# Attention mask of both pairs of heads added on VectorE instead of by identity products on TensorE

### Which function is being tuned?

```python
mask = (k <= q) & ((k < SINK) | (k >= q - WINDOW + 1))
scores = jnp.einsum('bhtd,bhsd->bhts', q, k_full) / np.sqrt(HEAD_DIM)
ms = jnp.where(mask, scores, floor)
row_max = jnp.max(ms, axis=-1, keepdims=True)
...
ex = jnp.exp(ms - row_max) * mask.astype(scores.dtype)
denom = jnp.maximum(jnp.sum(ex, axis=-1, keepdims=True), 1e-09)
return ex / denom
```

### What does the change do?

In `scores` the identity products of the pair `h` = 0 go, and so does TensorE's wait for the load of the mask; both pairs now make their two products for each head alike. In `row_max` VectorE adds the mask for both pairs, and the count of the semaphore between add and maximum follows.

```diff
             for j in (2 * h, 2 * h + 1):
...
                 window, sinks = score_cols(j)
-                if h:
-                    e.matmul(ph(j)[:, window], lhsT=q, rhs=keys(kv, 128 * qi, 384),
-                             start=True, stop=True)
-                    ins = e.matmul(ph(j)[:, sinks], lhsT=q, rhs=keys(kv, HALO + TOK, SINK),
-                                   start=True, stop=True)
-                    continue
                 e.matmul(ph(j)[:, window], lhsT=q, rhs=keys(kv, 128 * qi, 384),
-                         start=True, stop=False)
-                e.matmul(ph(j)[:, sinks], lhsT=q, rhs=keys(kv, HALO + TOK, SINK),
-                         start=False, stop=False)
-                if qi < 3:
-                    e.matmul(ph(j)[:, sinks], lhsT=idb, rhs=mkb[:, qi, 384:SC_N],
-                             start=False, stop=False)
-                    ins = e.matmul(ph(j)[:, window], lhsT=idb, rhs=mkb[:, qi, 0:384],
-                                   start=False, stop=True)
-                else:
-                    ins = e.matmul(edges(ph(j)[:, window]), lhsT=idb,
-                                   rhs=mke, start=False, stop=True)
+                         start=True, stop=True)
+                ins = e.matmul(ph(j)[:, sinks], lhsT=q, rhs=keys(kv, HALO + TOK, SINK),
+                               start=True, stop=True)
             ins.then_inc(sc_done, 1)
...
         def row_max(u, h):
             e.wait_ge(sc_done, 2 * u + h + 1)
-            if h:
-                qi = u % NQI
-                ...
-                e.wait_ge(mask_done, u + 1)
+            qi = u % NQI
+            if qi < 3:
+                sc = pair(h, 0, [[516, 2], [1, 384]])
+                e.tensor_add(sc, sc, mask_of(qi, 0, 384))
+                sc = pair(h, 384, [[128, 2], [1, 4]])
+                e.tensor_add(sc, sc, mask_of(qi, 384, SC_N)).then_inc(mask_done, 1)
+            else:
+                sc = pair(h, 0, [[516, 2], [256, 2], [1, 128]])
+                e.tensor_add(sc, sc, mke.unsqueeze(1).to_broadcast([128, 2, 2, 128])
+                             ).then_inc(mask_done, 1)
+            e.wait_ge(mask_done, 2 * u + h + 1)
             e.reduce_max(s_max[u % 2][:, 2 * h:2 * h + 2], pair(h, 0, [[512, 2], [1, SC_N]]),
                          AX.X, negate=True).then_inc(max_done, 1)
```

More of the change, by code:

```diff
@@ L535, in scores @@
                 e.wait_ge(v_done, NB)
-                e.wait_ge(mk_ld, 32)
             if u % 4 == 0 and h == 0:
```

### What does the profiler show before the change?

The page is one execution under the profiler, slowest core; times in us unless marked ns, Lnnn a source line. Parts: engine busy times, 40 slices in busy tenths (PEclk is TensorE's granted clock), DMA queues, the critical chain, the costliest instruction groups (busy, mean ns, idle before and its releaser), DMA issues.

```text
span 2664.3 us, 32381 instructions; the slowest of 8 cores (2636.6 to 2664.3 us)
## 1 busy us (share of the span) xinstructions
PE 2552.1 (96%) x12408; PEld 1183.8 (44%) x12408; DVE 662.2 (25%) x1350; ACT 451.5 (17%) x940; POOL 158.3 (6%) x301
## 2 busy tenths in 40 slices
PE   5999997949999999999999979999999999999998
PEld 2554543514444444444444434444444444444444
DVE  4527875834441111111110110121111111101111
ACT  3436664612111110011100000001100111000000
POOL 0000000000001000000000000000000000000000
PEclk9999998979999999999999989999999999999999
DMA  8607577587648644444449995664444444446660
GB/s 222 166 8 115 89 114 122 87 170 186 212 174 176 107 74 79 76 76 79 74 77 99 92 175 105 138 142 74 77 80 73 78 79 73 78 74 140 143 134 32
DMA packets 223734, 290.98 MB, mean 109 GB/s; under 512 B 160600, under 2 KB 160600, under 8 KB 217048
## 3 DMA queue, kind: packets, MB, share of 16 engines
q0 software_dynamic: 43584, 159.40, 36.5%
q1 hardware_dynamic: 180000, 129.51, 22.1%
HBM read 372.75 MB, written 37.75 MB: 154 GB/s over the span
## 4 chain that ended last, share of the span: by engine, by line
PE 86%; SPq 6%; DMA 5%; DVE 1%; issue 1%; ACT 0%; DVEq 0%; POOL 0%; ACTq 0%; POOLq 0%
PE pb L640 23%; PE pb L628 23%; PE pb L664 17%; PE pb L525 8%; PE pb L508 7%; SPq L405 5%; PE pb L466 2%; PE pb L480 2%; DMA pt<-pr 2%; DMA out<-osb 1%; SPq L368 1%; PE pb L575 1%; DMA wvt_sb<-wvt 1%; PE pb L553 1%; PE pb L546 1%
## 5 line engine op out<-in xcount | busy, mean ns | idle before, releaser
L640 PE MATMUL pb<-xn2T,wr 128*128 128x512 bf16 x2816 | 622.1, 379 | 1.6 <-DMA wr<-ut 1.6
L628 PE MATMUL pb<-xn2T,wr 128*128 128x512 bf16 x2816 | 622.1, 379 | 1.2 <-DVE x L706 1.2
L640 PEld LDWEIGHTS pb<-xn2T,wr 128*128 128x128 bf16 x2816 | 275.7, 98 | 333.9 <-issue 2.1
L628 PEld LDWEIGHTS pb<-xn2T,wr 128*128 128x128 bf16 x2816 | 275.3, 98 | 333.8 <-issue 1.6
L900 ACT ACTIVATE silu<-pb,gs_sb 128x512 f32<-128x512 f32 x176 | 121.0, 688 | 1410.6 <-PE pb L628 1410.6
L664 PE MATMUL pb<-wr,h_a 128*128 128x512 bf16 x1536 | 338.1, 383 | 17.2 <-DVE osb L790 15.2
L664 PE MATMUL pb<-wr,h_b 128*128 128x512 bf16 x1280 | 277.6, 379 | 0.0
L508 PE MATMUL pb<-xnT,wqb 128*128 128x512 bf16 x1024 | 241.4, 380 | 0.0
L664 PEld LDWEIGHTS pb<-wr,h_a 128*128 128x128 bf16 x1536 | 150.8, 98 | 203.5 <-issue 25.8
L525 PE MATMUL pb<-wot,ao 128*128 128x512 bf16 x1024 | 224.8, 381 | 0.3 <-ACT pr L865 0.2
L775 DVE SCALAR_TENSOR_TENSOR h_a<-pb,us_sb,silu 128x512 bf16<-128x512 f32 x96 | 72.1, 751 | 588.7 <-PE pb L640 588.7
(11 more groups left out here) (77 smaller groups left out, 1174.1 us busy)
## 6 DMA issues: line engine op xcount, KB each, us to landing
wr<-gt POOLq DMA_DIRECT2D x88, 512.0 KB, 5.1
wr<-ut POOLq DMA_DIRECT2D x88, 512.0 KB, 5.1
wr<-dnt POOLq DMA_DIRECT2D x88, 512.0 KB, 5.9
xb<-xo SPq DMA_DIRECT2D x16, 1024.0 KB, 10.7
x<-xo SPq DMA_DIRECT2D x16, 1024.0 KB, 6.0
x1spill<-x SPq DMA_DIRECT2D x16, 1024.0 KB, 4.7
x1r<-x1spill SPq DMA_DIRECT2D x64, 256.0 KB, 11.3
out<-osb SPq DMA_DIRECT2D x64, 256.0 KB, 9.2
```

Source lines behind the costliest of these rows:

```text
L628: ins = e.matmul(ph(4 * (i % 2) + grp), lhsT=wring[w % NSLOT][:, 128 * dc:128 * dc + 128], rhs=xn2T[grp][:, :, dc, :], start=(dc == 0), st ...
L640: ins = e.matmul(ph(4 * (i % 2) + 2 + grp), lhsT=wring[(w + 1) % NSLOT][:, 128 * dc:128 * dc + 128], rhs=xn2T[grp][:, :, dc, :], start=(dc ...
```

### How fast was the old version?

| what | value |
|---|---|
| time, median of 3 runs | 2666.37 us (2652.69 to 3126.3) |
| the profiled execution | 2665.84 us, span 2664.3 us on its slowest core |
| TensorE busy | 2552.1 us, 96% of the span |
| VectorE busy | 662.2 us, 25% |
| ScalarE busy | 451.5 us, 17% |
| TensorE idle before the product with the values (L575), 240 to 620 us | 38.8 us, of it 38.6 us waiting for the transposed probabilities |
| chain that ended last | TensorE 86%, SyncE's queue 6%, DMA 5%, VectorE 1% |

### What happened to the run time?

Run time went up by 0.57%.

The changed kernel takes 2674.99 us (median of 18 runs), the kernel before 2661.98 us (18 runs): 0.57% slower, ratio 1.0057 with a 95% interval of 1.003 to 1.0084, which is 8 to 22 us. About 28 us had been forecast; 13 us lie between the medians, about 15 us by the ratio. Executions in which the cores of a die show a lower granted clock take longer and are left out of the ratios; on the chip of the first four experiments they were most, those of the kernel before too, so those kernels have no ratio here and are read from cores and executions at the higher clock.

What follows compares the result with a forecast made beforehand. TensorE sets the attention loop's pace before, VectorE after the change. 19 us from 52 units plus 13 us from 12 make 32 us, less 4 us hidden: 2694 us, 1.0% slower, range 2672 to 2714 us (8 chances in 10).

Steps and rivals of the forecast that it cites:

- TensorE's relief: Attention loop: dropping the identity products frees TensorE about 0.24 us a unit, which only turns into waiting.
- waits only once, 0.43 us: VectorE's chain per unit: idle 0.43 us against a 0.80 us add, so 52 units grow about 0.37 us, 19 us.
- The 12 tiles with the full mask: Units whose mask covers everything: add costs 1.23 us, slack about nothing, each grows 1.1 us, 13 us together.
- Stretches that wait for the transposed probabilities: Where TensorE already waits, 38.6 us in all, VectorE's longer chain is partly hidden: 4 us taken off.
- The other side: Attention loop: VectorE's small operations close up, TensorE keeps the pace, 64 units gain 0.24 us each: 2651 us.
- the clock: New gaps on TensorE might lower its granted clock, 1.00 before; main route to over 2% slower, chance 0.07.

Runs made afterwards that it cites:

- the first four experiments: Mask of pair h = 0 done both ways, not at all, by VectorE on plain tiles only, or half and half there; plain units 5.36, 5.07, 5.36, 5.18 us.

### Why was the prediction right in its sign and wrong in its size?

The forecast was 2694 us, 28 us more than before; the kernel took 2674.99 us, 13 us more, near the lower end of the stated 2672 to 2714 us.

**Main cause, as measured.** The second mask add makes VectorE's in-order chain the longer of the two, and TensorE's relief only becomes waiting. In 42 undisturbed units of the loop the kernel before takes 223.0 us, the changed one 234.4 us, one with the identity products kept and the add made as well 234.6 us, and one with neither 212.6 us. The give, that is how much longer VectorE's chain could be before a unit grows, was 0.71 us in a plain unit, and the new add takes 0.79 us. Whether TensorE makes the products or not changes 0.2 us where VectorE also adds; the loss in the whole loop is 11.4 us (median of the cores), of the 13 us between the medians of the times. In the loop's last units, where VectorE also adds the output projection and set the pace already, a unit grew by the whole add, from 5.95 to 6.75 us.

**The step that failed: VectorE "waits only once, 0.43 us".** The prediction took the idle time in brackets for all the give that the chain had. It charged 0.80 us for the new add, let 0.43 us of it vanish, and so made a plain unit 0.37 us longer. Measured were 0.07 us: 5.29 us before, 5.36 us after; over 52 units that is 4 us and not 19. The give was 0.71 us, and the kernel before shows it. At the loop's start VectorE is behind and runs without waits, later it waits in each unit (VectorE's timeline, kernel before, core 1, with one row of TensorE; first the start, then rows of the steady state):

```profile
210.79 0.97 DVE L741 TENSOR_REDUCE stats<-pb 128x2 f32<-128x776 f32 x1
...
212.20 0.55 DVE L752 TENSOR_SCALAR pr<-pr,stats 128x388 bf16<-128x388 bf16 x2
212.67 0.96 DVE L741 TENSOR_REDUCE stats<-pb 128x2 f32<-128x776 f32 x1
213.55 0.16 DVE L747 TENSOR_SCALAR stats<-stats 128x2 f32<-128x2 f32 x1
213.81 0.17 DVE L749 RECIPROCAL stats<-stats 128x2 f32<-128x2 f32 x1
214.08 0.55 DVE L752 TENSOR_SCALAR pr<-pr,stats 128x388 bf16<-128x388 bf16 x2
214.55 0.69 DVE L738 TENSOR_TENSOR pb<-pb,mke 128x512 f32<-128x512 f32 x1
215.34 0.97 DVE L741 TENSOR_REDUCE stats<-pb 128x2 f32<-128x776 f32 x1
...
505.22 0.16 DVE L747 TENSOR_SCALAR stats<-stats 128x2 f32<-128x2 f32 x1
505.49 0.17 DVE L749 RECIPROCAL stats<-stats 128x2 f32<-128x2 f32 x1
505.76 0.55 DVE L752 TENSOR_SCALAR pr<-pr,stats 128x388 bf16<-128x388 bf16 x2
...
506.15 0.17 PE L548 MATMUL pb<-kvb,q 128*128 128x4 bf16 x1
...
508.65 0.55 DVE L752 TENSOR_SCALAR pr<-pr,stats 128x388 bf16<-128x388 bf16 x2
```

The two normalising multiplications have a record of 0.55 us together, but what comes behind them starts 0.47 us after their start (212.20 to 212.67, 214.08 to 214.55). A whole unit, from maximum to maximum, takes 4.55 us (210.79 to 215.34). In the steady state of the same trace the same two steps are longer.

The add behind the multiplications of 505.76 starts at 506.43, 0.67 us later, and the maximum behind those of 508.65 at 509.63, 0.98 us later. Against 0.47 us that is a give of 0.20 and 0.51 us, together 0.71 us; the profile attributes 0.43 us of it to a wait. Of the rest, 0.08 us twice lay under records that end after the next instruction could have started, and 0.12 us in a gap (506.31 to 506.43) for which the profile names no wait; by the code the add waits there for its score products, whose last record ends at 506.32. The whole units differ by 0.74 us (5.29 and 4.55 us); the last 0.03 us are spread over the other steps. 4.58 us (5.29 less 0.71) and the 0.79 us of the new add make 5.37 us; 5.36 us were measured. The Trainium skill (Perfetto Trace Analysis, Per-engine timelines) says the same of VectorE's records: they run until the write is acknowledged, while the next instruction may start its reads before. The trace agrees, with 0.47 against 0.55 us.

The test of that size: with only half the mask moved to VectorE, an add of 0.54 us, the unit fell to 5.18 us. With a give of 0.43 us it would have grown.

**The 12 tiles with the full mask: "about nothing" of slack, 1.1 us each.** Measured were 0.59 us (5.45 to 6.04 us). A unit is longer there before the change, 5.45 against 5.29 us; its identity products cover all columns. So VectorE did have give: its chain with one full add takes 4.90 us without waits (seen where only the plain tiles were moved to VectorE, which put it behind at these tiles), 0.55 us less than the unit. The new full add costs 1.13 us to the maximum (500.08 to 501.21 in the kernel after; the prediction had 1.23 us, as it put the two adds end to end, and let 0.1 us of it vanish), and 1.13 less 0.55 is 0.58 us. The sum with both sizes put right is 52 x 0.07 + 12 x 0.59 = 10.7 us, against 11.4 us in the loop. That the two are so close is partly luck: the sum takes every unit for one of the steady state, while units at both ends of the loop, where VectorE ran without waits already, paid up to the whole add, and the other units with waits vary.

**Stretches that wait for the transposed probabilities: 4 us taken off.** The runs neither bear this out nor refute it: the 21 distances outside the undisturbed units (the stretches with such waits and the loop's last units) took 177.7 us before and 178.9 us after (medians of the cores, which spread over 10 us and more).

**The other side, and the clock.** The rival of the prediction, that the small operations close up and TensorE keeps the pace (2651 us), named the right weakness: VectorE did have more give. The give was not in the small operations: they start 0.26 or 0.27 us after one another at the loop's start and in the steady state alike (505.22, 505.49, 505.76 us). It lay behind the multiplications. TensorE's relief was sized about right, at 0.24 us a unit: with neither the products nor the add a plain unit took 5.07 us, 0.22 us less. But the give was 0.08 us too little to keep even the old 5.29 us of a plain unit, and 0.58 us too little for the full mask. The granted clock didn't fall with the new gaps on TensorE: 1.00 from 470 to 520 us, with TensorE busy for 47.86 of 50 us.

### What carries over to other kernels?

The idle time that a profile attributes can be less than what an in-order engine has to give: here it was 0.43 of 0.71 us. The give is the time of a round less that of the same round where the engine runs without waits, and a trace can hold such a round, as here at the start of the loop, when the engine catches up. Taking work from the engine that sets the pace pays only until the next chain sets it: work out both per unit, for each kind of unit, before moving a piece; here half the plain mask was still covered (5.18 us a unit), the whole was not.

### What did the runs show of the hardware that wasn't expected?

Small dependent operations of VectorE cost far more here than their records: a [128 x 2] operation with a record of 0.16 or 0.17 us holds up the next one, which waits for its result, for 0.26 or 0.27 us (213.55 to 213.81 to 214.08 in the kernel before), while after the maximum, with a record of 0.96 us, the next, which doesn't wait for that maximum, starts after 0.88 us (212.67 to 213.55). Records alone thus give a wrong chain in both directions.
